# Loading a small LoRA factor first and splitting it on ScalarE ahead of the layer norm

## The edit

B is brought in a form of 64 columns per chunk (Bq and Bk once, Bv and zeros), 128 KB instead of 256 KB, into a place of its own, and its transfer becomes the first of ScalarE's queue. ScalarE makes the high part before its part of the layer norm, in two copies: one reads the first 32 columns three times (a broadcast) and writes 96, the other copies the last 32. GpSimd makes the low part in two subtractions over the same places. The semaphores count two instead of one.

```diff
-        b_lo, b_raw = sb("b_lo", 170, [KT, P], F32R), sb("b_raw", 170, [KT, P])
+        b_lo = sb("b_lo", 170, [KT, P], F32R)
+        b_raw = sb("b_raw", 200, [KT, 2 * HD])
...
+        def b_places(tile):
+
+            return tile[:, :, 0:STACK].rearrange("p c (i n) -> p c i n", i=3), tile[:, :, STACK:P]
+
+        b_sources = b_raw[:, :, 0:HD].unsqueeze(2).to_broadcast([P, KT, 3, HD]), b_raw[:, :, HD:2 * HD]
...
             pool.wait_ge(xn_ready, TT)
-            pool.wait_ge(b_hi_done, 1)
-            nc.gpsimd.tensor_tensor(b_lo[:], b_raw[:], b_hi[:].bitcast(F32), ALU.subtract).then_inc(b_lo_done, 1)
+            pool.wait_ge(b_hi_done, 2)
+            for raw, lo, hi in zip(b_sources, b_places(b_lo[:]), b_places(b_hi[:])):
+                nc.gpsimd.tensor_tensor(lo, raw, hi.bitcast(F32), ALU.subtract).then_inc(b_lo_done, 1)
...
+            act.dma_start(b_raw[:], lora_b).then_inc(b_loaded, 16)
             for t in range(QT, TT):
                 act.dma_start(x_raw(t), x[t]).then_inc(x_loaded[t], 16)
-            act.dma_start(b_raw[:], lora_b).then_inc(b_loaded, 16)
             act.dma_start(a_raw[0:HD], lora_a).then_inc(a_loaded, 16)
             act.dma_start(bias[:], bias_cols).then_inc(bias_loaded, 16)
+            act.wait_ge(b_loaded, 16)
+            for dst, raw in zip(b_places(b_hi[:]), b_sources):
+                hi_of(dst, raw).then_inc(b_hi_done, 1)
             for n in range(2):
                 normalise_act(n, xn[:, X_ORDER[n], :], x_raw(X_ORDER[n]), n)
             ln1_hi(0)
             ln1_hi(1)
-            act.wait_ge(b_loaded, 16)
-            hi_of(b_hi[:], b_raw[:]).then_inc(b_hi_done, 1)
             ln1_hi(2)
             ln1_hi(3)
...
-        "lora_b_in": np.concatenate([qk, qk, qk, a["Bv"], none]).T.reshape(KT, P, P).transpose(1, 0, 2),
+        "lora_b_in": np.concatenate([qk, a["Bv"], none]).T.reshape(KT, P, 2 * HD).transpose(1, 0, 2),
```

More of the change, by code:

```diff
@@ L313, in project_u @@
                 if pair == 0:
-                    pe.wait_ge(b_hi_done, 1)
+                    pe.wait_ge(b_hi_done, 2)
                 pe.wait_ge(ln_hi_done, 2 * (pair + 1))
@@ L319, in project_u @@
                     if a_lo and pair == 0:
-                        pe.wait_ge(b_lo_done, 1)
+                        pe.wait_ge(b_lo_done, 2)
                     for c in range(KT):
```

## The program it belongs to

```python
def lora_linear(x, W, b, Bm, Am):
    out = jnp.einsum('bld,od->blo', x, W) + b
    upd = jnp.einsum('blr,or->blo', jnp.einsum('bld,rd->blr', x, Bm), Am)
    return out + SCALING * upd
...
q = _split(lora_linear(x, Wq, bq, Bq, Aq))      # k, v alike
attn = jax.nn.softmax(jnp.einsum('bhqd,bhkd->bhqk', q, k) * SCALE, axis=-1)
out = jnp.einsum('bhqk,bhkd->bhqd', attn, v)
return lora_linear(out.transpose(0, 2, 1, 3).reshape(B, L, H * hd), Wo, bo, Bo, Ao)
...
x = x + attn(layernorm(x))
h = silu(layernorm(x) @ w_gate) * (layernorm(x) @ w_up)
x = x + sparsify_2to4(h) @ w_down
```

## The kernel as it stood

| what | value |
|---|---|
| time, median of 3 runs | 158.85 us (158.74 to 159.28) |
| the profiled execution: its time, its span | 158.42 us, 156.6 us (slowest of 8 cores, 154.8 to 156.6) |
| busy share of the span: TensorE, VectorE, ScalarE, GpSimd | 95%, 75%, 52%, 27% |
| chain that ended last, share of B's transfer (`b_raw`) | 7% of the span |
| that transfer in the chain | issued at 1.66 us, 10.71 us long |
| DMA share of the stretches 0 to 10, 10 to 16, 16 to 20, 20 to 24 us | 0.72, 1.03, 0.99, 0.99 |
| granted TensorE clock in these stretches | 1.00 |

### One profiled run, no edit

How to read it: one execution, slowest core, us unless ns; L and a number is a source line. 1 busy time by engine, 2 the same in 40 slices (tenths; PEclk the granted TensorE clock), 3 DMA queues, 4 the chain that set the end, 5 groups by cost and what they waited for, 6 DMA issues and landing times.

```text
span 156.6 us, 2861 instructions; the slowest of 8 cores (154.8 to 156.6 us)
## 1 busy us (share of the span) xinstructions
PE 149.4 (95%) x1177; PEld 118.0 (75%) x1177; DVE 117.5 (75%) x165; ACT 81.4 (52%) x111; POOL 43.0 (27%) x38
## 2 busy tenths in 40 slices
PE   7967999999999999999999999999999999999993
PEld 2446986776677676565566888999899999988892
DVE  0496969998972769778877489888888989689522
ACT  0388844745478976878301497826683540530200
POOL 5146958699999900000001000000000000000000
DMA  4999999900293003930049800680700000000003
GB/s 108 215 219 380 356 282 302 280 25 0 50 332 158 2 4 69 326 144 4 0 113 365 324 5 0 197 342 1 268 0 4 0 0 0 4 2 0 0 0 134
DMA packets 6076, 19.65 MB, mean 125 GB/s; under 512 B 816, under 2 KB 1072, under 8 KB 5808
## 3 DMA queue, kind: packets, MB, share of 16 engines
q1 hardware_dynamic: 5440, 18.48, 36.5%
q10 hardware_dynamic: 624, 0.99, 2.5%
HBM read 18.95 MB, written 0.52 MB: 124 GB/s over the span
## 4 chain that ended last, share of the span: by engine, by line
PE 81%; DVE 8%; DMA 7%; POOL 1%; issue 1%; ACT 1%; ACTq 1%; POOLq 0%
PE quad L638 8%; DMA b_raw<-lora_b_in 7%; DVE neg_max L984 6%; PE bank L461 4%; PE quad L642 4%; PE bank L297 3%; PE bank L298 3%; PE bank L299 3%; PE quad L391 3%; PE quad L445 2%; PE quad L621 2%; PE last L621 2%; PE bank L621 2%; PE last L619 2%; PE quad L619 2%; PE bank L619 2%
## 5 line engine op out<-in xcount | busy, mean ns | idle before, releaser
L984 DVE TENSOR_REDUCE neg_max<-quad 128x4 f32<-128x2048 f32 x8 | 18.3, 2293 | 2.3 <-PE quad L391 2.1
L752 ACT ACTIVATE gu_hi<-gu_raw 128x1024 fp32r<-128x1024 f32 x16 | 16.3, 1051 | 0.0
L719 POOL TENSOR_TENSOR gu_lo<-gu_raw,gu_hi 128x1024 fp32r<-128x1024 f32 x6 | 14.2, 2383 | 0.0
L691 POOL TENSOR_TENSOR rstd<-var_eps,neg_half 128x1 f32<-128x1 f32 x6 | 3.4, 571 | 36.5 <-DVE var_eps L953 36.5
L695 POOL TENSOR_TENSOR wqk_lo<-wqk_raw,wqk_hi 128x512 fp32r<-128x512 f32 x8 | 12.3, 1570 | 2.2 <-ACT wqk_hi L752 2.1
L1001 DVE TENSOR_TENSOR gu_lo<-gu_raw,gu_hi 128x1024 fp32r<-128x1024 f32 x10 | 11.9, 1221 | 0.5 <-ACT gu_hi L752 0.5
L816 ACT ACTIVATE probs<-quad 128x1024 f32<-128x1024 f32 x11 | 10.9, 1023 | 1.8 <-PE quad L445 1.2
L638 PE MATMUL quad<-dn_lo,hT_hi 128*128 128x512 f32 x28 | 10.9, 390 | 0.0
L638 PE MATMUL quad<-dn_hi,hT_hi 128*128 128x512 f32 x28 | 10.9, 390 | 0.0
L904 ACT ACTIVATE h_abs<-h 128x512 f32<-128x512 f32 x6 | 3.8, 633 | 12.8 <-DVE h L1143 12.8
L506 PE MATMUL last<-warm 128*128 128x512 bf16 x29 | 9.3, 470 | 1.0 <-POOL warm L678 1.0
(11 more groups left out here) (212 smaller groups left out, 431.8 us busy)
## 6 DMA issues: line engine op xcount, KB each, us to landing
gu_raw<-w_gu_in SPq DMA_DIRECT2D x16, 512.0 KB, 8.2
dn_raw<-w_down_in SPq DMA_DIRECT2D x8, 512.0 KB, 6.7
wqk_raw<-w_qk_in SPq DMA_DIRECT2D x3, 512.0 KB, 12.5
wv_raw<-w_v_in SPq DMA_DIRECT2D x1, 1024.0 KB, 15.3
wo_raw<-w_o_in SPq DMA_DIRECT2D x1, 1024.0 KB, 21.3
x_other<-x_in ACTq DMA_DIRECT2D x2, 256.0 KB, 6.0
y<-x_in SPq DMA_DIRECT2D x2, 256.0 KB, 5.7
wqk_raw<-w_qk_in SPq DMA_DIRECT2D x2, 256.0 KB, 10.4
```

The lines of the kernel that those rows point to most:

```text
L719: nc.gpsimd.tensor_tensor(piece(WLO, s, p), piece(RAW, s, p), piece(WHI, s, p).bitcast(F32), ALU.subtract).then_inc(lo_done[s, *p], 1)
L752: return nc.scalar.activation(dst, src, ACT.Copy)
L984: nc.vector.tensor_reduce(neg_max[:, g, t, 0:P:HD], quad[:], AX.X, ALU.max, negate=True)\
```

## On the chip

Change in run time: +1.5%.

The changed kernel took 160.92 us (median of 6 runs, 159.85 to 161.64) against 158.51 us for the kernel before on the same chip: a ratio of 1.015, interval 1.0119 to 1.0181, so 1.5% slower. The forecast was 158.2 us. Three executions of two kernels in the experiments, in which cores of one die showed a clock of 0.82 to 0.83 and the time was 175 us or more, are left out of the times and ratios.

A forecast was written before the change was run, and what follows sets the result against it. It took TensorE to be held by B's transfer, b_hi, b_lo and u. b_lo 0.83 us earlier, with 0.2 us charged for x's later tiles, left 0.6 us: predicted 158.2 us, range 157.6 to 158.9.

The forecast's parts named there:

- what B ahead of x's tiles costs them: ScalarE's queue: x's tiles issued 0.44 us later, behind 128 KB; charged 0.2 us.
- the slack: Between landing of x's tiles and start of their statistics: 0.8 and 0.9 us, about what the delay comes to.
- the sum: b_lo on GpSimd 0.83 us earlier, 0.2 us charged for x's later tiles, leaving 0.6 us.
- The term of 0.2 us: Charge for x's tiles on ScalarE's queue being issued 0.44 us later, behind B's 128 KB.
- its strongest rival: x's tiles over 1.2 us late; statistics, transposes and u slip; 159.4 us; chance 0.10 of slower by over 0.3%.
- B leaves the path: Ahead of u: B's transfer and b_hi leave the chain; GpSimd waits for the last normalised tile instead, at 11.75 us.
- 0.83 us less: GpSimd's low part of B, b_lo, ends at 13.65 instead of 14.48 us; wqk_lo and the rest move with it.
- the estimated 1.9 us: GpSimd: two subtractions for b_lo, put at 1.9 us, where one needed 1.31 us.
- The 0.55 us behind that estimate: GpSimd: a one-element operation in the same trace, 0.55 us, used to estimate the second subtraction's start.

## Afterwards

### Why the prediction was wrong

**The main cause of the slowdown.** The last x tile comes late, because B was put ahead of it on its queue. On the slowest cores VectorE starts that tile's statistics at 11.75 us in place of 8.85 us, 2.90 us later, and the span grew by 2.8 us. With B's transfer put back behind x's tiles, its high part back between the copies of the transposed tiles, and all else kept, the kernel took 158.19 us, a ratio of 0.9996 to the kernel before; the change as a whole gave 1.015.

**The step that failed: what B ahead of x's tiles costs them.** The prediction said that the tiles come one issue (0.44 us) and 128 KB later, about as much as the 0.8 and 0.9 us between their landing and their use, and charged 0.2 us. So the slack was to absorb nearly all of B's delay, and nothing was charged for what the last tile meets once it is later: the q and k weights on the other queue. Median starts of the last tile's statistics over the eight cores separate the two. They are 8.5 us in the kernel before, 9.2 us with B first and the weights held back until x had landed, 10.6 us with the change as it is. So B's place alone moved that start by 0.7 us, and sharing the DMA engines with the weights by 1.3 us more, which the sum had no term for. The split is rough, as some weights ran beside x's tiles in the kernel before too (0.70 MB on SyncE's queue by 8.0 us, of which x is 0.52 MB). The term of 0.2 us measured 2.1 us at the median and 2.9 us between the slowest cores.

**The slack was read from a core that does not stand for the others.** The distance between landing and use was read from a core on which the first tile landed late, so that VectorE, taking the tiles one after the other, was behind. With the change the first tile came early (its statistics start at 3.7 to 4.5 us in place of 4.1 to 6.1 us), VectorE then stood idle for the second and the fourth, 1.5 and 2.5 us on the slowest core, and the early first tile bought nothing. Nor could tile 1 fill the gap: the program puts its normalisation behind tile 3's statistics, so TensorE waited for both. Whether normalising it first would help was not tried.

**The way to a slower kernel was named, its mechanism only half.** The prediction gave, as its strongest rival, tiles more than 1.2 us late and a time of 159.4 us, and a chance of 0.10 to any slowdown over 0.3%. The tiles were later than that, and a second loss came with it: TensorE stood idle for 2.43 us ahead of a tile's transposes, and the granted clock on five of eight cores fell to 0.50 for some microseconds. In all six executions the slowest core was one with a fallen clock. From the last tile's statistics to the first row maximum such a core needs 14.42 us where one with its clock up needs 13.34 us. With filler matmuls in the gaps the clock was 0.998 to 1.0 on every core, the slowest core needed 13.34 us again, and the kernel took 159.79 us (ratio 1.0109); in part, it seems, because the last tile came earlier there, at 9.9 us in the median.

**What was right: B leaves the path, and the stretch behind x gets shorter.** The forecast was 0.83 us less. On the core that was slowest in the kernel before, core 5, the stretch fell from 14.46 to 13.34 us, so 1.1 us, more than forecast: two subtractions took 1.42 us on GpSimd, not the estimated 1.9 us. The 0.55 us behind that estimate is the time of raising one column to a power (`rstd`), not of a second start. On core 1, slowest after the change, the fallen clock took the same 1.1 us back.

**But that gain was worth less to the time than the sum took it for.** It was read from one core, that on which B came latest. In the same execution B's transfer stands in the chains of four of the eight cores; in those of the others it is an x tile (two) or TensorE's filler matmuls (two). The eight cores of the kernel before needed 13.3 to 14.5 us for the stretch, so between nothing and at most 1.1 us was to be had, and the time belongs to whichever core is last. With B, still narrow, moved to the other queue, behind that queue's two x tiles and ahead of the weights, no core waited for B, x's tiles were not held up, and the kernel still took 158.7 us, ratio 1.0013 (0.9982 to 1.0044). The slowest core then was the one whose x tiles came last (9.55 us). Whether a gain below 0.2% is there stays open.

**What was not to blame.** ScalarE's early copies ended at 5.4 us and it still waited 0.21 us for the first statistics. The narrow form with its two copies and two subtractions costs nothing that shows: kept alone it gave 0.9996 (0.996 to 1.0032). It seems rather to have softened the loss: with B wide and first the kernel took 161.8 us, ratio 1.0229 (1.0177 to 1.028), against 1.015 (1.0119 to 1.0181).

### What to carry to other kernels

In this kernel a transfer put first on a queue was paid for by what stood behind it there, and the price was not its bytes alone: the tile that it pushed back then ran beside the large transfers of another queue. Before moving one, look at which tile all engines wait for first (here the last input tile, to which the rest of the time hangs at a fixed distance: 13.3 us to the first maximum at full clock and 133 us from there), and keep that tile's place; look also at what the program puts behind that tile without need. A wait in the chain of one profiled core is a gain in the time only if the core that ends last has it in most runs; here four of eight cores had it.

### What the runs showed of the hardware that was not expected

- A second operation is cheap on GpSimd and ScalarE: 128x384 and 128x128 in a row took 1.42 us on GpSimd where one 128x512 took 1.31 us, and 0.72 us on ScalarE in place of 0.63 us.
- The granted clock fell for tile-sized gaps: TensorE idle 1.11 us and then 2.43 us ahead of two groups of transposes ran the next groups at 0.50, as did 1.08 and 1.19 us on another core, while a core with idle times of 0.89 and 0.92 us ahead of the same groups kept 1.00.
- Two queues with work got nearly the same number of packets (248 and 265) in a stretch of 4.65 us, 139 of them under 512 B, so an input tile of 256 KB had to share with weights that were not needed for some microseconds yet.
